# State-space phase: masks, exponentials and weights one tile further ahead, and a new order within a step

### Which function is being tuned?

```python
x = _silu(conv(xBC))[..., :D_INNER].reshape(B, L, NHEADS, HEADDIM)   # 8 heads of 32
def step(h, inp):
    x_t, B_t, C_t, dt_t = inp
    dA = jnp.exp(dt_t * A)[:, :, None, None]
    h = dA * h + dt_t[:, :, None, None] * x_t[..., None] * B_t[:, None, None, :]
    y_t = jnp.einsum('bhpn,bn->bhp', h, C_t) + D_param[None, :, None] * x_t
    return (h, y_t)
_, y = jax.lax.scan(step, h0, xs)
y = (y - mu) * jax.lax.rsqrt(var + LN_EPS) * ln_gamma + ln_beta
gate = jax.nn.sigmoid(y @ W_gate.T + b_gate)
y = gate * y
return jnp.concatenate([mlp_skip, y], axis=-1) @ W_out.T
```

### What was edited?

`products`, `mask`, `exponentials` and `weigh` each run one step earlier than before, so the steps begin at -2. On ScalarE the rows (`keep`) and the tanh (`squash`) come ahead of the exponentials of a step. On VectorE `add` moves from the end of its step to just behind `weigh`. Only the first four states are made ahead of the steps; the other three and the halved gate bias and output weights come between the first tiles, and the products of the first sequence wait for the states that they read.

```diff
-        STEPS = range(-1, NT - TILES + LOGITS + 1)
+        BC_FREE, FIRST_STATES = 3, 4
+        STATES = (4, 5, 5, 7)
+        STEPS = range(-2, NT - TILES + LOGITS + 1)
 # GpSimd
-                    if i + 1 < NT:
+                    if 0 <= i + 1 < NT:
                         skip(i + 1)
 # TensorE, outputs(t)
-                    pe.wait_ge(s.state_done, CHUNKS - 1)
+                    pe.wait_ge(s.state_done, STATES[t] if t < TILES else CHUNKS - 1)
 # TensorE, out(p, c)
+                    pe.wait_ge(s.halves_ready, 2)
 # TensorE, steps
-                pe.wait_ge(s.halves_ready, 2)
-                    if i + 1 < NT:
-                        products(i + 1)
+                    if i + 2 < NT:
+                        products(i + 2)
 # ScalarE, squash(p)
+                    act.wait_ge(s.halves_ready, 2)
 # ScalarE, steps
-                act.wait_ge(s.halves_ready, 2)
-                    if i + 1 < NT:
-                        exponentials(i + 1)
                     if 0 <= i - TURN < NT:
                         keep(i - TURN)
                     if (p := pair_due(i, GATE + 1)) is not None:
                         squash(p)
+                    if i + 2 < NT:
+                        exponentials(i + 2)
 # VectorE
-                nc.vector.tensor_scalar(half_bias[:, :], ...)
-                nc.vector.tensor_scalar(half_out[:, :], ...)
-                for c in range(CHUNKS - 1):
+                def halves_of():
+                    nc.vector.tensor_scalar(half_bias[:, :], ...)
+                    nc.vector.tensor_scalar(half_out[:, :], ...)
+
+                for c in range(FIRST_STATES):
                     next_state(c)
                 for i in STEPS:
-                    if 0 <= i < NT:
-                        weigh(i)
+                    if 0 <= i + 1 < NT:
+                        weigh(i + 1)
+                    if (n := due(i, ADD)) is not None:
+                        add(n)
                     if 0 <= i - FINISH < NT:
                         carry(i - FINISH)
                     if 0 <= i - NORMALISE < NT:
                         normalise(i - NORMALISE)
-                    if i + 1 < NT:
-                        mask(i + 1)
+                    if i + 2 < NT:
+                        mask(i + 2)
+                    if 0 <= i < CHUNKS - 1 - FIRST_STATES:
+                        next_state(FIRST_STATES + i)
+                    if i == CHUNKS - 1 - FIRST_STATES:
+                        halves_of()
...
                     if (n := due(i, ADD)) is not None:
-                        add(n)
                         moments1(n)
```

More of the change, by code:

```diff
@@ L795, in ssm_phase @@
         ps_out, ps_next, ps_bc, ps_y, ps_turn, ps_gate = core.bank[0], core.bank[1], core.bank[2], core.bank[3:5], core.bank[5], core.bank[6:8]
-        BC_FREE, Y_FREE, TURN_FREE, GATE_FREE = 3, (4, 5), 6, 7
+        BC_FREE, FIRST_STATES = 3, 4
+        STATES = (4, 5, 5, 7)
         FINISH, MOMENTS, NORMALISE, TURN, GATE, APPLY, OUT = 1, 2, 4, 5, 7, 9, 10
@@ L1098, in logits_of @@
                         nc.vector.max(core.top1[:, n * TILES + c, :], core.logits1[:, n * TILES + c, :])
-                nc.vector.tensor_scalar(half_bias[:, :], b_gate, 0.5, None, ALU.mult).then_inc(s.halves_ready, 1)
-                nc.vector.tensor_scalar(half_out[:, :], w_out[:, 2 * P:4 * P], 0.5, None, ALU.mult).then_inc(s.halves_ready, 1)
-                for c in range(CHUNKS - 1):
+                def halves_of():
+                    nc.vector.tensor_scalar(half_bias[:, :], b_gate, 0.5, None, ALU.mult).then_inc(s.halves_ready, 1)
+                    nc.vector.tensor_scalar(half_out[:, :], w_out[:, 2 * P:4 * P], 0.5, None, ALU.mult).then_inc(s.halves_ready, 1)
+                for c in range(FIRST_STATES):
                     next_state(c)
                 for i in STEPS:
-                    if 0 <= i < NT:
-                        weigh(i)
+                    if 0 <= i + 1 < NT:
+                        weigh(i + 1)
+                    if (n := due(i, ADD)) is not None:
+                        add(n)
                     if 0 <= i - FINISH < NT:
```

### What did one profiled run look like?

The page is one execution under the profiler, slowest core; times in us unless marked ns, Lnnn a source line. Parts: engine busy times, 40 slices in busy tenths (PEclk is TensorE's granted clock), DMA queues, the critical chain, the costliest instruction groups (busy, mean ns, idle before and its releaser), DMA issues. The chain is left out here.

```text
span 809.1 us, 21330 instructions
## 1 busy us (share of the span) xinstructions
PE 674.7 (83%) x7907; PEld 513.8 (64%) x7907; DVE 507.8 (63%) x1472; ACT 435.8 (54%) x1278; POOL 335.4 (41%) x417
## 2 busy tenths in 40 slices
PE   0889999979997799999976767678766899939995
PEld 0448777664655567778853655556555578729995
DVE  2365665627796755878746767777775466425663
ACT  0362556436664656887612767778765344314442
POOL 1000100001233343788755566555580277634453
PEclk9999999999999557999976889999887799979998
DMA  7287755575001211211000000000001800028662
GB/s 229 51 166 146 139 133 108 106 189 155 1 1 40 80 53 53 80 70 52 2 1 0 17 20 17 19 13 13 13 19 62 256 21 30 34 67 244 176 172 60
DMA packets 50357, 62.82 MB, mean 78 GB/s; under 512 B 5566, under 2 KB 30400, under 8 KB 50128
## 3 DMA queue, kind: packets, MB, share of 16 engines
q1 hardware_dynamic: 46960, 55.10, 26.2%
q0 software_dynamic: 3296, 6.37, 2.4%
HBM read 49.50 MB, written 12.40 MB: 77 GB/s over the span
## 5 line engine op out<-in xcount | busy, mean ns | idle before, releaser
L1402 ACT ACTIVATE at_probs<-banks,at_least 128x96 f32<-128x96 f32 (+1 forms) x512 | 123.3, 382 | 54.9 <-DVE at_least L1442 24.9
L210 PEld LDWEIGHTS banks<-w,f_gated 128*128 128x128 f32 x576 | 73.0, 192 | 26.3 <-issue 23.4
L199 PE MATMUL banks<-xnT,w 128*128 128x512 f32 x144 | 76.6, 631 | 2.6 <-ACT f_gated L303 2.6
L210 PE MATMUL banks<-w,f_gated 128*128 128x128 f32 x576 | 73.2, 275 | 0.0
L1352 PE MATMUL banks<-at_v_heads,at_probsT 128*32 128x36 f32 x2944 | 39.5, 212 | 36.1 <-DVE at_attended L1459 21.8
L1352 PEld LDWEIGHTS banks<-at_v_heads,at_probsT 128*32 128x32 f32 x2944 | 35.0, 120 | 53.3 <-issue 43.0
L705 POOL TENSOR_TENSOR late<-x_tokens,w_end 128x256 f32<-128x256 f32 x32 | 18.9, 615 | 120.2 <-ACT x_tokens L677 119.9
L303 ACT ACTIVATE f_hidden<-banks 128x512 f32<-128x512 f32 x64 | 37.9, 597 | 56.3 <-PE banks L199 56.0
L984 ACT ACTIVATE ss_decays<-ss_cum_spread,minus_cum 128x64 f32<-128x64 f32 x256 | 64.2, 340 | 6.3 <-DVE ss_weights L1038 6.3
L1323 PE MATMUL banks<-at_k_pairs,at_q_heads 64*128 64x192 f32 x512 | 64.7, 382 | 0.8 <-POOL at_k_pairs L1250 0.8
L1449 DVE STREAM_TRANSPOSE at_probsT<-at_probs 128x768 f32<-128x768 f32 x64 | 61.9, 967 | 4.1 <-ACT at_probs L1402 4.0
(11 more groups left out here) (243 smaller groups left out, 1563.7 us busy)
## 6 DMA issues: line engine op xcount, KB each, us to landing
late<-gates_by_expert SPq DMA_DIRECT2D x14, 1024.0 KB, 13.7
expert_up<-in_w_up SPq DMA_DIRECT2D x39, 258.0 KB
ss_cum_spread<-cum_rows SPq DMA_DIRECT2D x64, 128.0 KB, 2.8
sorted_x<-zeros SPq DMA_DIRECT2D x1, 2574.0 KB, 15.8
sorted_rows<-zeros SPq DMA_DIRECT2D x1, 2496.0 KB, 22.4
expert_x<-sorted_x SPq DMA_DIRECT2D x9, 264.0 KB, 6.5
e_residual<-sorted_rows SPq DMA_DIRECT2D x9, 256.0 KB, 3.1
x<-in_x SPq DMA_DIRECT2D x8, 256.0 KB, 7.1
```

The costliest lines, as they stand in the source:

```text
L199: nc.tensor.matmul(ps_up[(n * UPS + m) % 4][:, :], w_up[:, m * P:(m + 1) * P], core.xnT[:, n * SEQ:(n + 1) * SEQ], start=True, stop=True). ...
L210: last = nc.tensor.matmul(ps_down[n % 2][:, c * P:(c + 1) * P], held[:, c * P:(c + 1) * P], w_down[:, m * P:(m + 1) * P], start=(m == 0 an ...
L1402: last = nc.scalar.activation(probs[:, z % PROBS, u, g * KEYS + lo:g * KEYS + hi], ps_score(z)[:, g // 2, u, g % 2, lo:hi], ACT.Exp, bias= ...
```

### What were the times without the change?

| | us |
|---|---|
| median of 3 runs | 816.65 |
| lowest, highest | 813.71, 822.78 |
| the profiled execution's own time | 811.66 |
| its span in the profile | 809.1 |
| PE busy in the span | 674.7 (83%) |
| DVE busy | 507.8 (63%) |
| ACT busy | 435.8 (54%) |
| POOL busy | 335.4 (41%) |

### What happened to the run time?

New time over old: 1.0133, so slower.

| | us |
|---|---|
| changed kernel, median of 10 runs (lowest, highest) | 818.8 (816.53, 828.83) |
| kernel before, median of 10 runs (lowest, highest) | 811.92 (802.55, 822.78) |
| ratio | 1.0133, 95% interval 1.0088 to 1.0179 |
| the changed kernel's profiled execution, and its span | 820.64, 818.8 |

The change makes the kernel slower by 1.3%. A ratio leaves out executions that took over 1.5% more than the fastest of their kernel, so it is not the quotient of the medians. The kernel before takes other times on other chips and occasions (803.56 and 805.12 us as medians further down), so each run is set against the kernel before on its own chip.

What follows compares the result with a forecast made beforehand. TensorE, nearly always at work in the state-space phase, was taken as the bound, so only its waits could be won: 2 + 1.5, about 3.5 us, plus 2 us from the clock, gave 811 us, range 801 to 819.

Steps and rivals of the forecast that it cites:

- they have a whole step to spare: ScalarE's order in the state-space phase: exponentials move behind a tanh waiting for TensorE, at no cost.
- The add and the weights: TensorE's waits for residual add (1.8 us) and weights (1.2 us), 283 to 390 us: mostly removed, about 2 us gained.
- The start: Start of the state-space phase: first product with weights some 2.7 us earlier, of which 1 to 2 us kept.
- The clock: TensorE's clock in the state-space phase: back to full a little sooner, 2 us more gained.
- The way to the other side: VectorE stops at weights awaiting the tile two before; 32 steps lose 0.3 us each: 826 us; slower by over 1%, 0.08.

Runs made afterwards that it cites:

- the tanh a step later: Changed kernel with ScalarE's order kept, but the tanh of a pair run one step later; 799.78 to 819.69 us in four executions, too scattered for a ratio.
- split start alone: Kernel before with only four states ahead of the steps, the other three and the halved weights between the first tiles; 802.03 us, 0.9955 of before.

### Why was the prediction wrong?

**The cause.** The slowdown of 1.3% (1.0088 to 1.0179) comes from ScalarE taking the tanh, which waits for TensorE's gate, ahead of the exponentials. With the tanh moved behind the exponentials and the rest of the change kept, the kernel takes 1.0005 of the time before (0.9949 to 1.0061). With rows and tanh ahead of the exponentials as the only change to the kernel before, it takes 1.0809. With the exponentials ahead of both rows and tanh the ratio is 1.0007, but only six of ten executions stand behind it, and the mean of all ten is 1.010 of the kernel before, so that run does not carry the point.

**The step that failed.** The prediction let the exponentials slip behind a tanh that waits for TensorE, and put the cost at nothing: "they have a whole step to spare". Counted from TensorE's need of the weights that held: its products' waits for weights, 1.2 us before, are gone. What it left out is VectorE, which makes the weights from the exponentials as the first thing in its step. When the exponentials are late VectorE stops there, 17.5 us in three places where it was 0.7 us before, and the `carry`, normalisation and `finish` behind, whose inputs were ready, come late with it; TensorE then waits 2.6 us for the finish and 0.9 us for the normalised rows. With the tanh last the 17.5 us were 0.9.

**The add and the weights: the term was right, and paid back.** The prediction put 2 us on removing TensorE's waits for the residual add and for the weights, 3.0 us before. They went, and 3.5 us of new waits took their place. The stretch from the first tile's `carry` to the last one's, as its length times its mean granted clock, is 100.0 us before, 97.3 with the tanh last and 98.4 with the tanh a step later, this one at the same mean clock of 0.82 as before. So in single traces a saving of about this size shows; in the measured time it does not (1.0005 with the tanh last).

**The start: right in kind.** The prediction had the first product with weights 2.7 us earlier and kept 1 to 2 us. Against the start of the phase's products it came 3.7 us earlier (264.57 - 255.39 against 268.93 - 256.08). The split start alone, on the kernel before, measured 0.9955 (0.9916 to 0.9995) of 803.56 us, or 3.6 us, with 0.4 to 6.7 us possible, so the 1 to 2 us are not refuted. In the changed kernel the gain is outweighed: with the start put back the kernel was at 1.0222, and with it at 1.0133, in another comparison.

**The clock: wrong in sign.** The prediction put 2 us of gain on a sooner return to full clock. In the trace TensorE stayed at half clock from its first product with weights, at 264.6 us, to 327 us, where the kernel before was back at 315 us, and fell again for a few microseconds three times (near 338, 355 and 390 us). Over the same stretch of tiles the mean was 0.74 against 0.82: (1 - 0.74) x 138 = 35.9 us lost against (1 - 0.82) x 122 = 22.0, which is 13.9 of the 16 us that the stretch grew by.

**The way to the other side** was named, but through another wait: VectorE stopping at the weights until the products of the tile two before are done, with 0.3 us lost in each step. That wait was 1.5 us in the changed kernel from 283 to 390 us, and 7.5 us with the tanh last, where nothing was lost. VectorE did stop at the weights, but for the exponentials, in about every second step.

**Luck.** The measured 818.8 us lies within the predicted 801 to 819 us, but only because the forecast was counted down from 816.65 us, the median of three executions of the kernel before, which ten put at 811.92. As a ratio the forecast was 0.993 (811 to 816.65) and the result 1.013.

**What stays open.** That the order causes the loss is shown; how the loss reaches the time is not. TensorE's waits for other engines hardly grew (3.0 to 3.5 us), and most of the loss in the traces is the clock, which is not shown to follow from the order. With the tanh last, too, the clock was back only near 319 us, in an execution with a span of 803.9 us, and fell twice more; with the split start alone it fell once, near 331 us; the kernel before, with waits of its own, kept 1.00 from 315 to 413 us. With the exponentials first again one execution had a span of 822.3 us at a mean clock of 0.868, which is 713.8 us of full clock, less than in any execution of the kernel before: there the clock alone, without the tanh in front, cost as much as the change did.

The span times the mean granted clock, averaged over all executions, sizes the parts without single traces. On one chip it is 722.4 us for the kernel before (19 executions), 717.4 with the split start alone (10), 715.6 with the exponentials first again (10) and 722.9 with the start put back and the tanh in front (4); on another, 720.1 before (13) and 717.0 with the tanh last (10). The changed kernel has 724.9 (12), in a comparison where the kernel before has one such value, 722.5. So with the order put right the change needs less full-clock time than the kernel before, and with the tanh in front it does not. How much of this is the order's is open: for one kernel these means differ by 2 us between chips, and with the exponentials first by 1.5 us between its four slowest executions, at the lowest clocks, and the other six. What is saved the clock took back: its means are 0.900 before, 0.896, 0.883 and 0.880 in that order on the first chip, 0.894 and 0.891 on the second. For the tile ahead and the add first by themselves there is only 715.6 against 717.4, too little to show a gain.

### What carries over to other kernels?

On an engine with a fixed order, ask of each operation moved up not only whether it has the time, but what stands behind it: an operation that waits for another engine's work of the same step belongs last, or a step later, when its input has long been there. Lead on one engine is no slack for the engine that takes its result first thing in a step; follow the wait one engine further, to what is queued behind the taker. And where one engine is the bound and its clock moves, multiply a stretch's length by its mean granted clock before blaming waits: here 2.1 us of 16 were waiting. Do so for every execution: with the exponentials first again the mean clock of one and the same kernel lay between 0.868 and 0.897, and its time between 801 and 825 us.

### What did the runs show of the hardware?

Half clock can last long under unbroken work. In the changed kernel TensorE issued products back to back from about 264.6 to 327 us, busy for all of 24 us from 303 to 327 us, at a granted clock of 0.50, that is 1.2 GHz. The products' own times bear the record out: the 32 products of a tile took 1.92 us then and 1.12 us at full clock. The full clock was back near 290 us with the split start alone, 315 us before and 327 us after, in one execution each, while up to there TensorE's program was the same apart from the step at which `products` runs and the waits for states and halved weights. Later falls of a few microseconds came after 10.00 of 10 busy microseconds (tanh last, at 363.7 us) as well as after 9.04 of 10 (changed kernel, at 337.8 us), and did not come after 8.82 of 10 (kernel before, 350 to 360 us). Nothing in these runs shows what decided these moments. The Trainium skill, "TensorE: Matmul & The Clock Gate", section "Part 1: The HAM clock gate (the "warmup" mystery)", says that "the default state is throttled, and activity releases the throttle"; some 60 us of unbroken products without a release do not agree with that as it stands, and the measurement decides.
